# Sixteen unread bfloat16 matmuls per chunk in the softmax edge pass of a four-layer graph network

## What was changed

A bfloat16 tile of ones, 128x512, and one more PSUM bank are set up for the pass. GpSimd fills the tile once, and TensorE waits for that once, ahead of the pass. In each step of the narrow path TensorE then issues matmuls of 128x128 weights and 512 columns from this tile into the new bank, which nothing reads: five behind the transposes of the next chunk, five behind the sums of the last one and six behind the products of the next one.

```diff
--- before.py
+++ after.py
@@ -1267,7 +1267,9 @@
         t_ps = [ps(f"t{n}") for n in range(2)]
         x_ps = [ps(f"x{n}") for n in range(2)]
         agg = [ps(f"agg{n}") for n in range(2)]
-        max_ps = ps("max")
+        max_ps, warm_ps = ps("max"), ps("warm_ps")
+        warm = sb("warm", [P, 512], BF16)
+        warm_ready = sem("warm_ready")
         key_ready, key_free = [sem(f"key_ready{b}") for b in range(2)], sem("key_free")
         turned, rows_T_ready, rows_T_free = sem("turned"), sem("rows_T_ready"), sem("rows_T_free")
         x_ready, x_free, logits_chain = sem("x_ready"), sem("x_free"), sem("logits_chain")
@@ -1299,6 +1301,7 @@
 
             @block.gpsimd
             def _(pool):
+                pool.memset(warm[:], 1.0).then_inc(warm_ready, 1)
                 pool.memset(shift_row[:], START).then_inc(row_cleared, 1)
                 both_paths(pool, m, lambda wide: gather_program(pool, k, m, s, k.table[1], wide))
 
@@ -1331,9 +1334,15 @@
 
             @block.tensor
             def _(pe):
+                pe.wait_ge(warm_ready, 1)
+
                 def path(wide):
                     W, G, per = shape(wide)
                     windows_of = lambda at: tile_windows(pe, nc, k, m, at)
+
+                    def keep_warm(count):
+                        for n in range(count):
+                            pe.matmul(warm_ps[:], warm[:, 0:P], warm[:], start=True, stop=True)
 
                     def turn_rows(at):
                         pe.wait_ge(arrived(s, at), (at.turn + 1) * 16 * C)
@@ -1391,13 +1400,16 @@
                         if following:
                             turn_rows(following)
                             rel = windows_of(following)
+                            keep_warm(5)
                         if last:
                             last_rel = windows_of(last)
                             open_sums(last)
                             sums(last, last_rel)
+                            keep_warm(5)
                         turn_maximum(now)
                         if following:
                             products(following, rel, lambda: spread_maximum(now))
+                            keep_warm(6)
                         else:
                             spread_maximum(now)
```

## The computation

```python
Q = jnp.einsum('nd,hed->hne', x, Wq)
K = jnp.einsum('nd,hed->hne', x, Wk)
Qr = Q[:, row]
logits = (Qr * K[:, col]).sum(-1) / scale
alpha = jax.nn.softmax(logits, axis=1)
msg = Qr * alpha[..., None]
agg = jax.vmap(lambda m: jax.ops.segment_sum(m, col, num_segments=n))(msg)
...
return (hs + res) @ Wo.T + bo
```

## Where the time went without the edit

| | before |
|---|---|
| time, median of 3 runs | 6006.18 us (5997.7 to 6017.66) |
| the profiled execution's own time | 5994.31 us |
| its span from first to last instruction | 5992.4 us |
| PE busy, over the span | 3639.4 us (61%) |
| POOL busy, over the span | 3164.0 us (53%) |
| DVE busy, over the span | 1923.1 us (32%) |
| ACT busy, over the span | 1092.5 us (18%) |
| mean granted TensorE clock, over the span | 0.573 |
| first product matmul and last sum matmul of the softmax pass | 1671.2 us and 3036.1 us |

### Its profile

The page is one execution under the profiler, slowest core; times in us unless marked ns, Lnnn a source line. Parts: engine busy times, 40 slices in busy tenths (PEclk is TensorE's granted clock), DMA queues, the critical chain, the costliest instruction groups (busy, mean ns, idle before and its releaser), DMA issues. The chain is left out here.

```text
span 5992.4 us, 68114 instructions
## 1 busy us (share of the span) xinstructions
PE 3639.4 (61%) x17820; PEld 3043.6 (51%) x17821; DVE 1923.1 (32%) x5579; ACT 1092.5 (18%) x1587; POOL 3164.0 (53%) x3317
## 2 busy tenths in 40 slices
PE   3656665668667777777767477777777523333335
PEld 1645555557366666666666344455554423323334
DVE  3932222224443334333345333333333500000002
ACT  1000000000210101110135344444454500000001
POOL 3866666661245555555510265565565266666663
PEclk8555555555755555555568566666666655555556
DMA  3521111111412222222210222222222211111111
GB/s 116 173 56 43 43 42 43 43 43 30 155 49 54 57 56 55 57 57 55 57 35 17 71 79 78 80 79 79 77 83 78 62 46 46 45 46 46 45 46 50
DMA packets 257189, 369.94 MB, mean 62 GB/s; under 512 B 57438, under 2 KB 177173, under 8 KB 257045
## 3 DMA queue, kind: packets, MB, share of 16 engines
q0 software_dynamic: 100352, 205.72, 13.0%
q1 hardware_dynamic: 156697, 162.73, 9.2%
HBM read 329.23 MB, written 39.00 MB: 61 GB/s over the span
## 5 line engine op out<-in xcount | busy, mean ns | idle before, releaser
L712 POOL DMA_INDIRECT m_rows<-table,m_idx x2352 | 2251.2, 957 | 1392.0 <-issue 703.9
L712 POOL DMA_INDIRECT m_more<-table,e_idx x480 | 453.1, 944 | 285.8 <-DVEq L981 149.3
L1003 PE MATMUL e_agg<-e_weights,m_ones 128*128 128x32 f32 x1568 | 481.0, 399 | 37.2 <-issue 37.1
L1063 PE MATMUL e_agg<-e_onehot,m_rows 128*128 128x16 f32 x1568 | 351.9, 375 | 249.2 <-DMA m_rows<-table,m_idx 201.6
L1002 PE MATMUL e_agg<-e_weights,m_more 128*128 128x16 f32 x1152 | 334.0, 366 | 266.2 <-issue 146.5
L706 PE MATMUL e_agg<-m_zeros 1*128 1x128 bf16 (+2 forms) x392 | 158.9, 405 | 526.3 <-DVEq L1045 489.3
L1063 PEld LDWEIGHTS e_agg<-e_onehot,m_rows 128*128 128x128 f32 x1568 | 342.0, 330 | 261.8 <-issue 259.5
L1003 PEld LDWEIGHTS e_agg<-e_weights,m_ones 128*128 128x128 f32 x1568 | 427.3, 332 | 69.2 <-issue 69.1
L1002 PEld LDWEIGHTS e_agg<-e_weights,m_more 128*128 128x128 f32 x1152 | 312.3, 328 | 267.7 <-issue 267.6
L1380 PE MATMUL e_agg<-e_weights,m_rows 128*128 128x64 f32 x1568 | 356.4, 421 | 103.0 <-DVE e_weights L1497 72.2
L1147 PE MATMUL e_z<-e_w,e_filt 128*128 128x128 f32 x1568 | 346.0, 382 | 118.5 <-issue 115.5
(11 more groups left out here) (276 smaller groups left out, 5417.7 us busy)
## 6 DMA issues: line engine op xcount, KB each, us to landing
e_edge<-edge_T SPq DMA_DIRECT2D x98, 512.0 KB
m_rows<-table,m_idx POOLq DMA_INDIRECT x2352
lu_place<-lo_dram SPq DMA_DIRECT2D x49, 512.0 KB
e_key<-key_dram SPq DMA_DIRECT2D x98, 256.0 KB
key_dram<-key_out SPq DMA_DIRECT2D x13, 1024.0 KB
table<-m_rows SPq DMA_DIRECT2D x39, 256.0 KB, 2.3
m_more<-table,e_idx POOLq DMA_INDIRECT x480
m_x<-x_dram SPq DMA_DIRECT2D x6, 768.0 KB, 8.3
```

Of the source, the lines that this page charges most:

```text
L712: pool.indirect_dma_start(rows[:, t, :], None, table, bass.IndirectOffsetOnAxis(ap=idx[:, t:t + 1], axis=0)).then_inc(arrived, 16)
L1003: ins = pe.matmul(to[:, 1:3, cols], m.ones[:], both[:, t, :, :], start=False, stop=(t == C - 1))
L1063: ins = pe.matmul(agg[at.b][:, ds(rel[t], W)], s.rows[at.r][:, t, :], s.onehot[at.b][:, t * W:(t + 1) * W], start=False, stop=(t == C - 1))
```

## Expected

The VectorE-TensorE ring at the low clock was taken to bound the softmax pass; at the higher clock gathers limit at 10.0 us, plus 0.8 us allowance: 10.8 us, 3.1 us less over 98 chunks, 304 us, giving 5700 us (5610 to 5900).

## On the chip

The kernel needs nearly the same time, 0.45% more.

The kernel became slower by a little, and far from the forecast gain: 6041.0 us (median of 37 runs) against 6012.2 us for the kernel before (37 runs beside them), a ratio of 1.0045 with a 95% interval of 1.0033 to 1.0057. The profiled execution has a span of 6024.4 us against 5992.4 us before.

A forecast was written before the change was run, and what follows sets the result against it.

The forecast's parts named there:

- The clock rises: Softmax pass, TensorE: unread matmuls fill its pauses, so the granted clock leaves 0.51 (1.2 GHz) and its 10.2 us a chunk halves.
- The price of an unread matmul: TensorE, softmax pass: at most 0.60 us each at the lower clock, 0.30 us at the higher, so 4.8 us a chunk.
- VectorE's wait of 5.4 us is TensorE being slow: Before VectorE reads the transposed maximum: without this wait its ring is 8.5 us, 9.5 us with the TensorE round trip.
- The gathers are not what bounds it, since eight are 10.0 us and GpSimd waits for freed rows: Softmax pass: eight gathers take 10.0 us of a 13.9 us chunk, becoming the limit only after the change.
- The strongest way to the other side: Softmax pass: clock stays at 1.2 GHz, unread matmuls are pure load, about 19 us a chunk, 6500 us; slower had chance 0.16.

## Afterwards

### Why the prediction was wrong

The prediction was 5700 us (5610 to 5900), by a rise of the clock that would make each of 98 chunks 3.1 us shorter. The kernel took 6041.0 us against 6012.2 us before. **Main cause: each chunk of the softmax pass is a ring through GpSimd's indirect gathers, and TensorE's clock isn't part of it.** The matmuls of the sums and the transpose of the maximum end while a burst of eight gathers is under way, and in 80 of 98 chunks their signals are late, by a median of 4.05 and 3.87 us over all chunks. In 65 of the 80 the maximum's signal comes 1.7 to 1.9 us behind the end of the burst's last issue, in the other 15 between 0.7 us ahead of that end and 0.7 us behind it. VectorE needs them before it can free the rows for the next burst. With the gathers of this pass left out, the kernel before fell from 6130.8 to 5748.2 us on the same chip, at the same clock of 0.50 to 0.51, and the chunk from 13.9 to 10.06 us.

- **"The clock rises": right.** The granted clock went from 0.51 to 0.86 in the pass, and the sixteen records of the sums from 3.67 to 1.99 us. Before, TensorE had short f32 matmuls with a pause of 3.4 us in each chunk; after, the pauses are partly filled with 512-column matmuls. Without gathers, where TensorE pauses hardly at all, the clock was 1.00 with the unread matmuls, at 98% of busy time, and 0.50 without them, at 100%.
- **The price of an unread matmul: over-estimated, and of no weight.** It was taken as at most 0.30 us at the higher clock. Six take 1.46 us, and the record of one is 0.38 us (the median of all 1552), so they start (1.46 - 0.38) / 5 = 0.216 us apart. The Trainium skill, page "TensorE: Matmul & The Clock Gate", section "Wait — 56ns, not 53.3ns?", states 215.7 ns from start to start for 512 columns at the higher clock; the trace agrees.
- **"VectorE's wait of 5.4 us is TensorE being slow": wrong, and this is the step that failed.** The transpose of the maximum was seen to wait behind sixteen slow records, and the whole 5.4 us were credited to the clock. The trace of the kernel before said otherwise in two ways. The transpose began at 2316.79 and VectorE's read only at 2321.35, with nothing but 0.42 us of work between them; and the profile put the wait down to "remote", not to TensorE. With TensorE at 0.86 the wait was 5.46 us. Only when the gathers went did it fall, to 1.44 us, without any change to the clock.
- **"The gathers are not what bounds it, since eight are 10.0 us and GpSimd waits for freed rows": wrong.** An engine that waits can still be in the ring. Its 10 us start when VectorE frees the rows, VectorE's part starts when they have landed, and the two add up: 9.7 us of burst, 1.8 us from the end of the last issue to the signals and 2.5 us to the next burst are the 14.0 us of a chunk. With two of the eight gathers left out the kernel became 251 us faster, 2.6 us for each chunk, while GpSimd waited in both.
- **The strongest way to the other side was wrong too.** It had the clock stay low and the unread matmuls cost 5 us a chunk. The clock rose, and the matmuls cost next to nothing: without the five between the sums and the maximum the kernel was at 1.0044 of the kernel before, with them at 1.0045. They run in time in which the signals are late anyway.
- **What the change would be worth without gathers beside it.** With the gathers left out of both, the two kernels took 5748.2 and 5683.6 us, a gain of 65 us or 0.7 us a chunk, and not 3.1 us: there TensorE at 1.2 GHz is already at 10.06 us, and 9.3 us remain with the unread matmuls and the clock at 1.00.
- **The small loss.** The chunk grew from 13.91 to 14.20 us on average, 28 us in 97 chunks, which is the whole loss. Some 23 us of it lie in 15 chunks of the kernel before. In them GpSimd also copies indices, and one of its gathers takes 1.45 us in place of 0.94. In the kernel before, the maximum's signal came there a median of 10.2 us behind the first issue, ahead of the last landing at 11.8 us, and the chunk took 12.88 us; in the changed kernel the signal comes at 11.8 us and such a chunk takes 14.45 us. Another 4.5 us are the last two chunks, which have no gathers beside them, so that unread matmuls stand on the path: VectorE's wait is 3.6 and 3.3 us there (named as TensorE's), where it was 1.3 and 1.2 us, and without the five between the sums and the maximum these chunks fall from 12.24 and 11.99 us to 9.88 and 9.24 us. The other chunks nearly cancel. Why the signals no longer come early in the chunks with the copy isn't settled. It isn't the five, since such a chunk takes 14.48 us without them too.

One of those chunks in the kernel before, the long gather and the maximum's reduction:

```profile
2298.85 1.45 POOL L712 DMA_INDIRECT m_rows<-table,m_idx  x1 [0.30 <-issue]
...
2307.25 0.28 DVE L1475 TENSOR_REDUCE e_new_max<-e_max 4x1 f32<-4x128 f32 x1 [4.48 <-remote]
```

The last two chunks, before and after:

```profile
3007.43 0.28 DVE L1475 TENSOR_REDUCE e_new_max<-e_max 4x1 f32<-4x128 f32 x1 [5.32 <-remote]
...
3017.32 0.28 DVE L1475 TENSOR_REDUCE e_new_max<-e_max 4x1 f32<-4x128 f32 x1 [1.26 <-PE e_max L1363]
...
3027.18 0.28 DVE L1475 TENSOR_REDUCE e_new_max<-e_max 4x1 f32<-4x128 f32 x1 [1.18 <-PE e_max L1363]
```

```profile
3041.02 0.28 DVE L1487 TENSOR_REDUCE e_new_max<-e_max 4x1 f32<-4x128 f32 x1 [3.61 <-PE e_max L1372]
...
3053.01 0.28 DVE L1487 TENSOR_REDUCE e_new_max<-e_max 4x1 f32<-4x128 f32 x1 [3.31 <-PE e_max L1372]
```

The rows of the kernel before also point to the answer without an experiment. The last burst of the pass ends its issues at 3005.71 us, so the first of them is the last to wait for one. The second follows 9.89 us behind it, at a clock of 0.50, and of the work of a full chunk only the gathers are missing. (The third follows after 9.86 us, but there the transposes of a next chunk are missing as well.)

### What to carry to other kernels

Before a wait is credited to the speed of the engine that is waited for, compare the start of the releasing instruction with the end of the wait, and read what the profile names as its end: here a gap of 4 us behind 0.42 us of work was no queue of slow matmuls. Look for chunks at the edges of a pass in which one partner is missing; here they showed the period without it, at no cost. An engine that idles in each turn is not thereby off the path: add up the ring from the event that frees its buffer to the event that needs its result.

### What the runs showed of the hardware

- In this pass TensorE's matmuls that end late in a dense burst of GpSimd's indirect row gathers (128 rows of 512 bytes each, one issued every 1.25 us) raise their semaphores late: the sums' by a median of 4.05 us with eight gathers and 1.61 us with six. It is 0.01 us with no gathers, and with eight plain DMAs from SyncE or from GpSimd, which have mostly landed before those matmuls end. The late ones are raised together (2321.29 and 2321.32 us), mostly 1.6 to 1.9 us behind the end of the last issue. TensorE's records meanwhile start on time, so the trace doesn't tell whether the matmuls' results or only their signals are held, nor what holds them.
- Early in a burst there is no such delay. In the changed kernel ScalarE started on the transposes within 0.1 us of their end in 41 cases, the latest of them 5.05 us behind the first issue of a burst, while all 94 signals of sums whose matmuls ended 5.29 us or more behind it were late. In the kernel before, seven bursts had their first gather issued 2.8 us ahead of the other seven, and the sums' signals, due at 7.35 us, came on time. So the place of the signal in the burst matters here, and whether it is five gathers in a row that do it wasn't tested.
- It is not peculiar to this pass. In the filter pass of the kernel before, matmuls that started at 3855.00, 3856.40 and 3858.78 us raised their semaphores at 3863.49, 3863.55 and 3863.71 us, behind a burst of twelve whose issues ran from 3846.24 to 3861.09 us. In the lookup pass, where one gather is issued every 3.1 us, TensorE's signals came 0.01 us behind their matmuls.
- VectorE's signals to TensorE weren't late in the same bursts. In the changed kernel the column maxima were complete at 2321.71 us, 6.1 us into a burst, and TensorE's weight load on them started at 2321.85 us. Late in a burst no signal of ScalarE could be checked.

```profile
2321.50 0.21 DVE L1479 TENSOR_REDUCE e_col_max<-e_logit 128x4 f32<-128x32 f32 x1
2321.85 0.08 PEld L1372 LDWEIGHTS e_max<-m_ident,e_col_max 128*4 128x4 f32 x1 [0.23 <-issue]
```
